# Linear attention: the squares added over heads by GpSimd, and one set of products with ones per token group

## The chip, the cores and the metric

One Trainium2 chip. Each of its 8 cores computes one sequence of the batch (2048 tokens x 1024 features) with the same program; nothing is exchanged between cores. The metric is the device time of the slowest core in microseconds.

## The reference, cut

A macaron layer: half a feed-forward layer (attention with mixtures of value and output experts), a gated linear attention, and the same feed-forward layer again.

```python
x = x + 0.5 * ffn(layernorm(x))      # switch-head attention, H=8, E=8
x = x + attn(layernorm(x))
x = x + 0.5 * ffn(layernorm(x))

def attn(x):                          # H=8 heads of 128
    q = silu(x @ Wq.T); k = x @ Wk.T; v = x @ Wv.T
    z = cumlogsumexp(k, axis=time); k = exp(k - z)
    g = shifted(z) - z
    o = scan(S = exp(g) * S + k v^T;  o = q S * scale)
    gate = x @ Wg1.T @ Wg2.T
    o = o * rsqrt(mean(o * o, over all 1024 features) + EPS) * g_norm_weight
    o = o * gate * sigmoid(gate)
    return o @ Wo.T
```

The mean of o * o runs over all eight heads, so one number per token is wanted from eight heads' squares.

## The kernel before

X (residual, f32) and the normalized, transposed activations XN (bf16) stay in SBUF. The linear attention runs in 16 units: unit u works on a pair of heads (u // 4) and a group of 512 tokens (u % 4); in a unit, z is the head of the pair, with features in the partitions and tokens in the columns. Within a unit TensorE weaves the projections of the next unit (key, query, value groups) between the four chunks of this unit's state recurrence. ScalarE squares each head's output out of PSUM into a bf16 tile (GOTM), which also frees the output bank. In the middle of the next unit TensorE reduces the squares over the partitions by products with a column of ones, eight of 128x1 (four token tiles, two heads), and VectorE adds the result to a running sum over the pairs of heads; after the last pair come Ln and Exp on ScalarE and the output projection. GpSimd does the weight loads in program order: in this stage it waits for weights that are used up, loads the next ones, and then loads the first weights of the second feed-forward layer.

Of the kernel before, what the change touches and what calls it, by code (L numbers as in the profile page):

```python
# [6 lines left out]
F32 = mybir.dt.float32  # L7
# [6 lines left out]
D = 1024  # L14
# [26 lines left out]
class Engine:  # L41
# [23 lines left out]
    "g1_ps", "g1_ev", "kp_ps", "qp_ps", "vp_ps", "gp_ps", "pq_ev", "vev",  # L65
    "ke", "kcp", "ksc", "kcy", "klz", "kiz", "qm",
    "sc_ps", "ptm", "oc_ps", "st_ps", "spb", "gb", "og", "gnws",
    "sqb", "sq_ps", "ssq", "iv", "ivl", "inv",
    "wo_ps", "wo_add",
)  # L70
DMA_SIGNALS = ("ident_in", "const_in", "landed0", "landed1", "landed2", "landed3", "gsc0", "gsc1", "gbc", "y_out",
# [249 lines left out]
def build_program():  # L321
# [26 lines left out]
    with stk:  # L348
# [37 lines left out]
        class S:  # L386
# [9 lines left out]
         S.g1_ps, S.g1_ev, S.kp_ps, S.qp_ps, S.vp_ps, S.gp_ps, S.pq_ev, S.vev,  # L396
         S.ke, S.kcp, S.ksc, S.kcy, S.klz, S.kiz, S.qm,
         S.sc_ps, S.ptm, S.oc_ps, S.st_ps, S.spb, S.gb, S.og, S.gnws,
         S.sqb, S.sq_ps, S.ssq, S.iv, S.ivl, S.inv,
         S.wo_ps, S.wo_add) = (  # L400
            Signal(stk.enter_context(nc.semaphore(n)), 1) for n in COMPUTE_SIGNALS)
        (S.ident_in, S.const_in, S.landed0, S.landed1, S.landed2, S.landed3, S.gsc0, S.gsc1, S.gbc, S.y_out,
# [144 lines left out]
        RSTD = VACC[:, 48:64]  # L547
        STATS = (VACC[:, 64:76], VACC[:, 76:88])
        GNWS = LNS[:, 8:16]
        SSQ = LNS[:, 16:32]  # L550
        INV = LNS[:, 32:48]
        GB = (SCR, SC2)
        GTB = GTM[:, :].bitcast(BF16)
# [7 lines left out]
        def EKS(u):  # L561
            return (EXPT, CTXH)[u % 2][:, :]

        def SQ(z):
            return GOTM[:, z * 512:(z + 1) * 512]

        def SPB(c):
            return GFMH[:, (c % 2) * 256:(c % 2 + 1) * 256]
# [214 lines left out]
        def pool_program(e):  # L783
            gp = Engine(e)

            def cast_piece(p):
                if p >= 4:
                    gp.wait_ge(S.landed[p % 4], p // 4)
                S.landed[p % 4].on(gp.e.dma_start(P.all[p][1], P.all[p][0]))

            def cast(name):
                for p in range(*P.groups[name]):
                    cast_piece(p)

            def wait_free(name):
                kind = name[0] if isinstance(name, tuple) else name
                if kind == "fv0":
                    h = name[2] - 2
                    if h < 0:
                        gp.wait_ge(S.wo_ps, 32 * name[1])  # L800
                    elif h == 0:
                        gp.wait_ge(S.v_ps, (FH(name[1], 0) * NT + NT) * 2)
                    else:
                        gp.wait_ge(S.o_ps, slot_done(name[1], 4 * h - 1))
                elif kind == "fo0" and name[2] == 0:
                    gp.wait_ge(S.wo_ps, 32 * name[1])
                elif kind == "fo0":
                    gp.wait_ge(S.v_ps, (FH(name[1], name[2]) * NT + NT) * 2)
                elif kind == "qk":
                    gp.wait_ge(S.qk_ps, FH(name[1], name[2]) * 8)  # L810
                elif kind == "wg1":
                    gp.wait_ge(S.qk_ps, H * 8)
                elif kind == "gw":
                    gp.wait_ge(S.v_ps, H * 32)
                elif kind == "wo0":
                    gp.wait_ge(S.o_ps, slot_done(0, NSL - 5))

            def mask_largest(f):
                gp.wait_ge(S.o_m1, f + 1)
                S.o_eq.on(gp.e.tensor_tensor(OGS, OGP, spread8(OM1), ALU.subtract))  # L820
                gp.wait_ge(S.o_eq, f + 1)
                n = S.o_mk.on(gp.e.tensor_scalar(OGS, OGS, 0.0, None, ALU.is_lt))
                gp.wait_ge(S.o_mk, n)
                S.o_mk.on(gp.e.tensor_tensor(OGS, OGS, OGP, ALU.mult))

            def output_gates(f):
                gp.wait_ge(S.o_m2, f + 1)
                S.o_ge.on(gp.e.tensor_tensor(OGS, OGP, spread8(OM2), ALU.subtract))
                gp.wait_ge(S.o_ge, f + 1)
                n = S.o_gp.on(gp.e.tensor_scalar(OGS, OGS, 0.0, None, ALU.is_ge))  # L830
                gp.wait_ge(S.o_gp, n)
                n = S.o_gp.on(gp.e.tensor_tensor(OGS, OGS, OGP, ALU.mult))
                gp.wait_ge(S.o_gp, n)
                gp.wait_ge(S.o_w, f * 4 + 4)
                S.ogate.on(gp.e.tensor_tensor(GOTM[:, :].rearrange("p (g e) -> p g e", e=8), OGS,
                                              spread8(OM1), ALU.mult))

            def combine_tokens(f, m, pair, name):
                a, b, op = {"S3": ("A11", "A21", ALU.subtract), "S4": ("A12", "S2", ALU.subtract)}[name]
                gp.wait_ge(S.gctx, SL(f, m) * 4 + 2 * pair + 2)  # L840
                if m > 1 or pair:
                    gp.wait_ge(S.o_ps, OC(f, ("w", *before_pair(m, pair), LAST_OF[name])))
                for source in (a, b):
                    if source in COMB:
                        gp.wait_ge(S.comb, (SEV(f, m) * 2 + pair) * 2 + COMB[source])
                S.comg.on(gp.e.tensor_tensor(tokens_part(name, pair), tokens_part(a, pair), tokens_part(b, pair), op))  # L846

            for f in range(2):
                if f == 1:
                    gp.wait_ge(S.vp_ps, NU * 2)  # L850
                    cast(("fv0", 1, 0))
                    cast(("fv1", 1, 0))
                    gp.wait_ge(S.gp_ps, NU * 2)
                    cast(("qk", 1, 0))
                    gp.wait_ge(S.oc_ps, NU * 2)
                    gp.wait_ge(S.spb, NU * 4)
                    cast(("fsel", 1))
                else:
                    for name in early[0]:
                        cast(name)  # L860
                for n in range(NSL):
                    names = slot_loads(f, n)
                    pieces = [p for name in names for p in range(*P.groups[name])]
                    starts = {P.groups[name][0]: name for name in names}
                    for t2 in range(NT):
                        if n == 0 and t2 == 7:
                            mask_largest(f)
                        if n == 0 and t2 == 11:
                            output_gates(f)
                        for at, g in slot_groups(n):  # L870
                            if at == t2 and g[0] == "comb" and g[3] in ("S3", "S4"):
                                combine_tokens(f, g[1], g[2], g[3])
                        for k, p in enumerate(pieces):
                            if (5 + k * 11 // len(pieces) if n > 1 else k * 16 // len(pieces)) == t2:
                                if n > 1:
                                    gp.wait_ge(S.s_ps, (SL(f, n) * NT + t2) + 1)
                                if p in starts:
                                    wait_free(starts[p])
                                cast_piece(p)
                if f == 0:  # L880
                    cast("wo1")
                    for idx in range(4, 12):
                        hp, kind = (idx - 4) // 3, (idx - 4) % 3
                        gp.wait_ge((S.kp_ps, S.qp_ps, S.vp_ps)[kind], (hp * 4 + 4) * 2)
                        cast(("gw", idx))


        def pe_program(e):
# [283 lines left out]
                freed[("t", 1)] = (S.spb, u * 4 + j + 1)  # L1172

            def squares(u):
                pe.wait_bank(freed, 2)
                for j in range(4):
                    for z in range(2):
                        pe.wait_ge(S.sqb, UZ(u, z) + 1)
                        last = mm(BSC[0][:, j:j + 1], SQ(z)[:, j * 128:(j + 1) * 128], ONESB[:, 0:1],
                                  j == 0 and z == 0, True)  # L1180
                S.sq_ps.on(last)
                freed[2] = (S.ssq, u + 1)

            def output_job(i, dh):
                n = i * 2 + dh
# [44 lines left out]
            def gla():  # L1230
                for u in range(NU):
# [11 lines left out]
                    else:  # L1243
                        output_tile(1)
                    chunk(u, 1)
                    if u > 0:
                        squares(u - 1)
                    if more:
                        query_group(u + 1, 0)
# [23 lines left out]
        def act_program(e):  # L1273
# [146 lines left out]
            def gla():  # L1420
                for u in range(NU):
# [15 lines left out]
                    for z in range(2):  # L1437
                        act.wait_ge(S.oc_ps, UZ(u, z) + 1)
                        act.wait_ge(S.og, UZ(u, z) + 1)
                        act.wait_ge(S.sq_ps, u)  # L1440
                        S.sqb.on(act.e.activation(SQ(z), BO[z], AF.Square, scale=SCALE_GLA))
                inverse(3)

# [15 lines left out]
        def dve_program(e):  # L1459
# [292 lines left out]
                S.spb.on(v.tensor_copy(SPB(u * 4 + j), BST[:, 0:256]))  # L1752

            def sum_squares(u):
                hp, q4 = u // 4, u % 4
                ssq = SSQ[:, q4 * 4:(q4 + 1) * 4]
                dve.wait_ge(S.sq_ps, u + 1)
                if hp == 0:
                    S.ssq.on(v.tensor_copy(ssq, BSC[0][:, 0:4]))
                else:  # L1760
                    dve.wait_ge(S.ssq, u - 3)
                    S.ssq.on(v.tensor_tensor(ssq, ssq, BSC[0][:, 0:4], ALU.add))
                if hp == 3:
                    dve.wait_ge(S.ssq, u + 1)
                    S.iv.on(v.tensor_scalar(INV[:, q4 * 4:(q4 + 1) * 4], ssq, 1.0 / D, EPS_GLA,
                                            ALU.mult, ALU.add))

            def output_add(i, dh):
                n = i * 2 + dh
# [36 lines left out]
            def gla():  # L1806
                for u in range(NU):
# [14 lines left out]
                    state_copy(u, 1)  # L1822
                    if more:
                        scan(u + 1, 1)
                    if u > 0:
                        sum_squares(u - 1)
                    if not more:
                        add_tile(2)
# [104 lines left out]
```

## Time and profile before

| | us |
|---|---|
| median of 3 timed runs | 2748.45 |
| lowest, highest | 2745.42, 3277.0 |
| profiled execution, time | 2742.4 |
| profiled execution, span of the slowest core | 2740.8 |
| TensorE busy, whole span | 2677.1 (98%) |
| VectorE, ScalarE, GpSimd busy, whole span | 1965.9, 877.0, 654.0 |
| 1340 to 1390 us (linear attention): TensorE, VectorE, ScalarE, GpSimd busy | 49.30, 37.25, 36.26, 9.09 |
| one gate multiply of VectorE (mean), one square of ScalarE (mean) | 0.743, 0.609 |
| end of the last unit's chunks on TensorE | 1481.3 |
| last products with ones on TensorE | start 1488.03, 0.41 |

The granted TensorE clock is 1.00 from 1260 to 1520 us. A unit of the linear attention takes about 13.1 us. Busy times of pipelined matmuls overlap, so what a matmul costs is read from the starts of its neighbours. Idle time of an engine other than TensorE costs nothing by itself in this stage.

### The profile page before, as it was taken

The numbers are of one execution on the slowest core, as the hardware profiler recorded it, in microseconds if no ns is written. First come the engines' busy times: TensorE is split into PE (matmuls) and PEld (weight loads), VectorE is DVE, ScalarE is ACT, GpSimd is POOL, SyncE is SP. The second block draws the span as 40 slices with busy tenths as digits, with TensorE's granted clock in tenths as the row PEclk, the third lists the DMA queues.
The fourth block names the chain that finished last, engine by engine and source line by source line (L and its number), as shares of the span: only waits on it lengthen the run. The fifth ranks groups of instructions, "written<-read, shape, count | busy, mean of one in ns | idle before, by whom it ended". The sixth has DMA issues, their size and how long they took to land.

```text
span 2740.8 us, 52872 instructions; the slowest of 8 cores (2735.8 to 2740.8 us)
## 1 busy us (share of the span) xinstructions
PE 2677.1 (98%) x16564; PEld 1399.9 (51%) x16564; DVE 1965.9 (72%) x4506; ACT 877.0 (32%) x1507; POOL 654.0 (24%) x882
## 2 busy tenths in 40 slices
PE   6999999999999999999999799999999999999999
PEld 5445455555555555545665444555555555555554
DVE  5876868677777768666777587676868786777764
ACT  4122222222222222345774412222222222222232
POOL 2322223222222231320201032222223222222120
PEclk8999999999999999999999999999999999999999
DMA  9153434342434341484624225333334343333034
GB/s 182 26 88 65 69 66 74 62 70 49 72 62 74 65 74 36 76 118 68 68 37 59 37 35 95 53 65 68 69 64 74 63 73 59 59 65 72 34 83 158
DMA packets 221675, 190.96 MB, mean 70 GB/s; under 512 B 135776, under 2 KB 208992, under 8 KB 213216
## 3 DMA queue, kind: packets, MB, share of 16 engines
q0 software_dynamic: 132224, 84.98, 25.2%
q1 hardware_dynamic: 87680, 99.70, 12.9%
q10 hardware_dynamic: 1504, 2.92, 0.4%
q8 instruction: 144, 2.36, 0.3%
q14 instruction: 123, 1.01, 0.1%
HBM read 245.47 MB, written 8.91 MB: 93 GB/s over the span
## 4 chain that ended last, share of the span: by engine, by line
PE 92%; DVE 2%; DMA 2%; issue 2%; ACT 1%; SPq 0%; DVEq 0%; ACTq 0%; POOL 0%; POOLq 0%
PE psp L898 74%; PE pbt L898 9%; PE psb L898 8%; DMA QKW<-fk_t 1%; DMA GFMH<-fsel_t 1%; DMA X<-x 0%; SPq L726 0%; DVE ARN L1620 0%; DMA XN<-WDF 0%; ACT SCR L1425 0%; DVE X L1674 0%; DVE VACC L1472 0%; DVE U L1733 0%; DVE VACC L1473 0%; PE pbt L910 0%
## 5 line engine op out<-in xcount | busy, mean ns | idle before, releaser
L1674 DVE TENSOR_TENSOR X<-psp,X 128x512 f32<-128x512 f32 x756 | 515.6, 688 | 110.2 <-PE psp L898 101.4
L1360 ACT ACTIVATE EXPT<-psb 128x512 bf16<-128x512 f32 x512 | 305.5, 597 | 882.9 <-PE psb L898 882.7
L1596 DVE SCALAR_TENSOR_TENSOR VACC<-psp,GTM,VACC 128x128 f32<-128x128 f32 x1536 | 439.1, 343 | 163.5 <-PE psp L898 161.0
L1360 ACT ACTIVATE CTXH<-psb 128x512 bf16<-128x512 f32 x512 | 305.7, 599 | 699.8 <-PE psb L898 699.3
L898 PE MATMUL psp<-WA,XN 128*128 128x512 bf16 (+1 forms) x1792 | 389.2, 364 | 2.6 <-ACT QH L1308 2.2
L898 PE MATMUL psp<-WB,XN 128*128 128x512 bf16 x1280 | 300.6, 379 | 0.0
L898 PE MATMUL psp<-ARN,XN 128*128 128x512 bf16 x1280 | 299.1, 379 | 0.6 <-DVE VACC L1596 0.6
L898 PEld LDWEIGHTS psp<-WA,XN 128*128 128x128 bf16 x1792 | 174.6, 98 | 171.7 <-issue 3.5
L1593 DVE TENSOR_SCALAR VACC<-psp,GTM 128x128 f32<-128x128 f32 x512 | 155.4, 345 | 138.3 <-PE psp L898 133.9
L898 PE MATMUL psp<-XN,QKW 128*128 128x512 bf16 x1024 | 242.4, 380 | 0.0
L898 PE MATMUL psp<-WB,ARN 128*128 128x512 bf16 x880 | 210.3, 379 | 4.4 <-DVE ARN L1620 3.4
L898 PE MATMUL psp<-WDF,SCR 128*128 128x512 bf16 x864 | 212.9, 379 | 0.4 <-DVE X L1674 0.4
L898 PEld LDWEIGHTS psp<-ARN,XN 128*128 128x128 bf16 x1280 | 125.2, 98 | 138.9 <-issue 0.9
L898 PEld LDWEIGHTS psp<-WB,XN 128*128 128x128 bf16 x1280 | 125.2, 98 | 137.3 <-issue 0.3
L898 PE MATMUL psb<-QH,U 128*128 128x512 bf16 x512 | 194.1, 379 | 0.3 <-ACT CTXH L1360 0.3
L898 PE MATMUL psb<-QH,KH 128*128 128x512 bf16 x512 | 193.8, 379 | 0.0
L846 POOL TENSOR_TENSOR SC<-ARN 128x512 bf16<-128x512 bf16 x108 | 129.4, 1198 | 228.7 <-DVE ARN L1620 138.3
L846 POOL TENSOR_TENSOR SC<-ARN,SCR 128x512 bf16<-128x512 bf16 x108 | 124.8, 1156 | 145.2 <-DVE SCR L1639 145.2
L1620 DVE TENSOR_TENSOR ARN<-CTXF,ARN 128x1024 bf16<-128x1024 bf16 x248 | 158.8, 684 | 0.2 <-issue 0.2
L898 PE MATMUL psp<-ARN 128*128 128x512 bf16 x624 | 153.9, 379 | 3.4 <-DVE ARN L1620 3.4
L898 PEld LDWEIGHTS psp<-XN,QKW 128*128 128x128 bf16 x1024 | 100.0, 98 | 108.2 <-issue 1.2
L898 PEld LDWEIGHTS psp<-WB,ARN 128*128 128x128 bf16 x880 | 85.1, 98 | 94.7 <-issue 6.4
(185 smaller groups left out, 3488.2 us busy)
## 6 DMA issues: line engine op xcount, KB each, us to landing
ARN<-gsc SPq DMA_DIRECT2D x64, 1024.0 KB, 6.6
WA<-fv POOLq DMA_DIRECT2D x96, 128.0 KB, 3.9
WB<-fo POOLq DMA_DIRECT2D x96, 128.0 KB, 4.1
ARN<-fo POOLq DMA_DIRECT2D x96, 128.0 KB, 4.4
ARN<-fv POOLq DMA_DIRECT2D x80, 128.0 KB, 4.1
WB<-fv POOLq DMA_DIRECT2D x80, 128.0 KB, 3.8
WA<-fo POOLq DMA_DIRECT2D x64, 128.0 KB, 4.1
y<-X SPq DMA_DIRECT2D x15, 512.0 KB, 7.6
```

The source lines that it names most:

```text
L846: S.comg.on(gp.e.tensor_tensor(tokens_part(name, pair), tokens_part(a, pair), tokens_part(b, pair), op))
L898: return pe.e.matmul(out, lhsT, rhs, start=start, stop=stop, skip_group_check=True)
L1360: S.es.on(act.e.activation(ES(r), BS[r % 2], AF.Exp, scale=SCALE_FFN))
L1593: S.vacc.on(v.tensor_scalar(acc, part, gcol, None, ALU.mult))
L1596: S.vacc.on(v.scalar_tensor_tensor(acc, part, gcol, acc, ALU.mult, ALU.add))
L1620: S.gctx.on(v.tensor_tensor(GCTX.rearrange("p (x t) -> p x t", x=E)[:, :, c], TURNED(n)[:, c].rearrange("p (o t) -> p o t", o=1).to_broadc ...
L1674: S.o_ev.on(v.tensor_tensor(x, PSB[BANK["w", m, pair, chain]], x, ALU.add))
```

## The change

ScalarE writes the squares in f32 to a region of WDF that is free in this stage, not in bf16 to GOTM. GpSimd keeps one f32 running sum tile per token group (128x512) and adds each head's squares to it: one addition in a unit of the first pair of heads, two in the others; the last addition writes bf16 into GOTM. Only in units 12 to 15 does TensorE reduce over the partitions: four products with ones instead of eight, once per token group. VectorE then makes the mean plus epsilon straight from PSUM. In units 0 to 11 neither the products nor VectorE's copy or add are left. The additions stand in GpSimd's program between its weight loads: unit u-1's additions are issued ahead of the loads that belong to unit u, and the last unit's additions ahead of the loads of the second feed-forward layer. In unit 0 ScalarE waits once, per head, for the transposes that read the region of WDF.

```diff
@@ -547,7 +547,6 @@
         RSTD = VACC[:, 48:64]
         STATS = (VACC[:, 64:76], VACC[:, 76:88])
         GNWS = LNS[:, 8:16]
-        SSQ = LNS[:, 16:32]
         INV = LNS[:, 32:48]
         GB = (SCR, SC2)
         GTB = GTM[:, :].bitcast(BF16)
@@ -561,8 +560,19 @@
         def EKS(u):
             return (EXPT, CTXH)[u % 2][:, :]
 
+        WDG = WDF[:, :].bitcast(F32)
+
         def SQ(z):
-            return GOTM[:, z * 512:(z + 1) * 512]
+            return WDG[:, (4 + z) * 512:(5 + z) * 512]
+
+        def SQSUM(q4):
+            return WDG[:, q4 * 512:(q4 + 1) * 512]
+
+        def SQT(q4):
+            return GOTM[:, (q4 % 2) * 512:(q4 % 2 + 1) * 512]
+
+        def SQA(u):
+            return 2 * u + 2 - min(u + 1, 4)
 
         def SPB(c):
             return GFMH[:, (c % 2) * 256:(c % 2 + 1) * 256]
@@ -835,6 +845,21 @@
                 S.ogate.on(gp.e.tensor_tensor(GOTM[:, :].rearrange("p (g e) -> p g e", e=8), OGS,
                                               spread8(OM1), ALU.mult))
 
+            def add_squares(u):
+                hp, q4 = u // 4, u % 4
+                total = SQSUM(q4)
+                gp.wait_ge(S.sqb, UZ(u, 1) + 1)
+                if hp == 0:
+                    wait_turned(gp, 1, 12 + q4)
+                    S.sqa.on(gp.e.tensor_tensor(total, SQ(0), SQ(1), ALU.add))
+                else:
+                    gp.wait_ge(S.sqa, SQA(u - 4))
+                    n = S.sqa.on(gp.e.tensor_tensor(total, total, SQ(0), ALU.add))
+                    gp.wait_ge(S.sqa, n)
+                    if hp == 3 and q4 > 1:
+                        gp.wait_ge(S.sq_ps, q4 - 1)
+                    S.sqa.on(gp.e.tensor_tensor(SQT(q4) if hp == 3 else total, total, SQ(1), ALU.add))
+
             def combine_tokens(f, m, pair, name):
                 a, b, op = {"S3": ("A11", "A21", ALU.subtract), "S4": ("A12", "S2", ALU.subtract)}[name]
                 gp.wait_ge(S.gctx, SL(f, m) * 4 + 2 * pair + 2)
@@ -879,10 +904,16 @@
                                 cast_piece(p)
                 if f == 0:
                     cast("wo1")
-                    for idx in range(4, 12):
-                        hp, kind = (idx - 4) // 3, (idx - 4) % 3
-                        gp.wait_ge((S.kp_ps, S.qp_ps, S.vp_ps)[kind], (hp * 4 + 4) * 2)
-                        cast(("gw", idx))
+                    for u in range(NU):
+                        if u > 0:
+                            add_squares(u - 1)
+                        if u % 4 == 2:
+                            for kind in range(3):
+                                idx = 4 + u // 4 * 3 + kind
+                                if idx < 12:
+                                    gp.wait_ge((S.kp_ps, S.qp_ps, S.vp_ps)[kind], (u + 2) * 2)
+                                    cast(("gw", idx))
+                    add_squares(NU - 1)
 
 
         def pe_program(e):
@@ -1172,14 +1203,13 @@
                 freed[("t", 1)] = (S.spb, u * 4 + j + 1)
 
             def squares(u):
+                q4 = u - 12
                 pe.wait_bank(freed, 2)
+                pe.wait_ge(S.sqa, SQA(u))
                 for j in range(4):
-                    for z in range(2):
-                        pe.wait_ge(S.sqb, UZ(u, z) + 1)
-                        last = mm(BSC[0][:, j:j + 1], SQ(z)[:, j * 128:(j + 1) * 128], ONESB[:, 0:1],
-                                  j == 0 and z == 0, True)
+                    last = mm(BSC[0][:, j:j + 1], SQT(q4)[:, j * 128:(j + 1) * 128], ONESB[:, 0:1], j == 0, True)
                 S.sq_ps.on(last)
-                freed[2] = (S.ssq, u + 1)
+                freed[2] = (S.iv, q4 + 1)
 
             def output_job(i, dh):
                 n = i * 2 + dh
@@ -1243,7 +1273,7 @@
                     else:
                         output_tile(1)
                     chunk(u, 1)
-                    if u > 0:
+                    if u > 12:
                         squares(u - 1)
                     if more:
                         query_group(u + 1, 0)
@@ -1437,7 +1467,9 @@
                     for z in range(2):
                         act.wait_ge(S.oc_ps, UZ(u, z) + 1)
                         act.wait_ge(S.og, UZ(u, z) + 1)
-                        act.wait_ge(S.sq_ps, u)
+                        act.wait_ge(S.sqa, SQA(u - 1) if u else 0)
+                        if u == 0:
+                            wait_turned(act, 1, 10 + z)
                         S.sqb.on(act.e.activation(SQ(z), BO[z], AF.Square, scale=SCALE_GLA))
                 inverse(3)
 
@@ -1752,18 +1784,10 @@
                 S.spb.on(v.tensor_copy(SPB(u * 4 + j), BST[:, 0:256]))
 
             def sum_squares(u):
-                hp, q4 = u // 4, u % 4
-                ssq = SSQ[:, q4 * 4:(q4 + 1) * 4]
-                dve.wait_ge(S.sq_ps, u + 1)
-                if hp == 0:
-                    S.ssq.on(v.tensor_copy(ssq, BSC[0][:, 0:4]))
-                else:
-                    dve.wait_ge(S.ssq, u - 3)
-                    S.ssq.on(v.tensor_tensor(ssq, ssq, BSC[0][:, 0:4], ALU.add))
-                if hp == 3:
-                    dve.wait_ge(S.ssq, u + 1)
-                    S.iv.on(v.tensor_scalar(INV[:, q4 * 4:(q4 + 1) * 4], ssq, 1.0 / D, EPS_GLA,
-                                            ALU.mult, ALU.add))
+                q4 = u - 12
+                dve.wait_ge(S.sq_ps, q4 + 1)
+                S.iv.on(v.tensor_scalar(INV[:, q4 * 4:(q4 + 1) * 4], BSC[0][:, 0:4], 1.0 / D, EPS_GLA,
+                                        ALU.mult, ALU.add))
 
             def output_add(i, dh):
                 n = i * 2 + dh
@@ -1822,7 +1846,7 @@
                     state_copy(u, 1)
                     if more:
                         scan(u + 1, 1)
-                    if u > 0:
+                    if u > 12:
                         sum_squares(u - 1)
                     if not more:
                         add_tile(2)
```

## Rows read from the trace of the kernel before

**Rows 1.** Timeline inside a unit, TensorE: start us, us, engine, line, operation.

```profile
1364.76 0.27 PE L898 MATMUL pbt<-VH,CTXF 128*128 128x128 bf16 x2
...
1365.08 1.89 PE L898 MATMUL psp<-XN,WA 128*128 128x512 bf16 x8
...
1367.02 0.28 PE L898 MATMUL pbt<-VH,CTXF 128*128 128x128 bf16 x2
...
1367.14 1.89 PE L898 MATMUL psp<-XN,WA 128*128 128x512 bf16 x8
```

**Rows 2.** GpSimd on f32 (tile GOTM): duration ns min/median/max, first and last start.

```profile
L835 POOL TENSOR_TENSOR GOTM<-ARN,SC x2: 1964/1966/1967, 130.6 to 1628.5; 128x1024 bf16<-128x1024 f32 x2
```

**Rows 3.** Timeline from 1465 us: GpSimd's loads, and TensorE's first selection product.

```profile
1465.34 1.08 POOL L789 DMA_DIRECT2D WA<-fv  x2 [49.92 <-PE pbt L898]
...
1487.68 1.10 POOL L789 DMA_DIRECT2D GFMH<-fsel_t  x2
...
1514.55 1.95 PE L898 MATMUL psp<-GFMH,XN 128*128 128x128 bf16 x32 [0.58 <-DVE X L1773]
```

More of the change, by code:

```diff
@@ L67 @@
     "sc_ps", "ptm", "oc_ps", "st_ps", "spb", "gb", "og", "gnws",
-    "sqb", "sq_ps", "ssq", "iv", "ivl", "inv",
+    "sqb", "sqa", "sq_ps", "iv", "ivl", "inv",
     "wo_ps", "wo_add",
@@ L398, in build_program @@
          S.sc_ps, S.ptm, S.oc_ps, S.st_ps, S.spb, S.gb, S.og, S.gnws,
-         S.sqb, S.sq_ps, S.ssq, S.iv, S.ivl, S.inv,
+         S.sqb, S.sqa, S.sq_ps, S.iv, S.ivl, S.inv,
          S.wo_ps, S.wo_add) = (
```

## The prediction

> Where the change acts, the linear attention stage, TensorE sets the time: it is busy 49.30 of 50 us, VectorE 37.25, GpSimd 9.09, at full granted clock. So only TensorE work that disappears, or a new wait of TensorE, counts.
>
> Removed: with the products with ones in between, the next key/query group starts 0.32 us after the state product; without them, 0.12 us [rows 1]. The eight products, shown as 163 ns each, thus cost about 0.20 us per unit because they overlap. Twelve sets vanish (2.4 us), and four sets halve (0.4 us): -2.8 us. VectorE loses twelve or more copies and adds of 0.15 us, which lie off the path.
>
> Added: one or two GpSimd adds per unit. A GpSimd multiply of 1,024 f32 columns took 1.97 us [rows 2], so I estimate 1.0 us for 512, 2.2 us for a unit with the handshake. The next squares come some 13 us later, so ScalarE does not wait. In the last unit the squares end at about 1484.3 us, the adds at 1486.5, and the product with ones stood at 1488.0: about 1.5 us to spare.
>
> Moved: GpSimd issues in program order, and the loads for the second feed-forward layer now stand behind the last addition. They began at 1465.34 [rows 3] and will begin near 1486.5, 21 us later. Their last issue, the selection weights at 1487.68 [rows 3], moves to about 1509 and lands 3 to 4 us after, at 1512 to 1513. TensorE used them at 1514.55 [rows 3], and would ask about 2.8 us earlier. I expect a wait of about 1 us there. Net: -2 us.
>
> The strongest way to slower: the moved loads meet the transposes of the third normalization, run slower by a third (8 us), and the start of the feed-forward layer waits with them: a loss of 9 to 10 us against 2.8 gained, about 2755 us.
>
> Contention between the f32 adds and VectorE is a smaller risk; the query product ends just before the scores that need it.
>
> I predict 2746.5 us, with a range from 2740 to 2755. Chances: faster by over 2% 0.01, within 2% 0.98, slower by over 2% 0.01.

## The result and the profile after

The changed kernel takes 1.0027 times as long as the kernel before (95% interval 1.002 to 1.0035), about 7.4 us more of 2744. The medians are 2752.16 and 2743.99 us. The ratios here and below leave out runs that a lower chip clock disturbed; the medians do not, so ratios are what is compared.

| profiled execution | before | after |
|---|---|---|
| span of the slowest core | 2740.8 | 2746.5 |
| median span of the 8 cores | 2738.75 | 2744.55 |
| TensorE busy | 2677.1 | 2681.9 |
| GpSimd busy | 654.0 | 692.2 |
| TensorE instructions | 16564 | 16452 |

TensorE has 112 instructions fewer and is busy longer. First the part that the change removes. This is the timeline of the kernel after, core 6, inside an ordinary unit (start us, us):

```profile
1373.84 1.89 PE L929 MATMUL psp<-XN,WA 128*128 128x512 bf16 x8
...
1375.79 0.28 PE L929 MATMUL pbt<-VH,CF 128*128 128x128 bf16 x2
1375.90 1.89 PE L929 MATMUL psp<-XN,WA 128*128 128x512 bf16 x8
```

From the start of the state product to the start of the next group of the projections it is 0.11 us here, against 0.32 us with eight products in between [rows 1]. Only 16 products with ones are left, and GpSimd has the additions. Tile GOTM of the kernel after, 1260 to 1490 us, and then tile WDF, GpSimd (duration ns min/median/max, first and last start):

```profile
L929 PE MATMUL psp<-ONESB,GOTM x16: 163/163/167, 1439.7 to 1484.0; 128*128 128x1 bf16 x16
```

```profile
L857 POOL TENSOR_TENSOR WDF<-WDF x12: 1267/1278/1338, 1328.8 to 1480.1; 128x512 f32<-128x512 f32 x12
L861 POOL TENSOR_TENSOR WDF<-WDF x8: 1263/1266/2011, 1330.2 to 1423.7; 128x512 f32<-128x512 f32 x8
L854 POOL TENSOR_TENSOR WDF<-WDF x4: 1265/1272/1726, 1272.5 to 1316.5; 128x512 f32<-128x512 f32 x4
```

An addition takes 1.27 us when nothing disturbs it, and up to 2.01 us otherwise. Now the loads of the second feed-forward layer, the selection weights (for choosing the experts) last, and what waits for them. This is the timeline of the kernel after, core 6, GpSimd and then TensorE; [rows 3] show the same place before:

```profile
1480.13 1.27 POOL L857 TENSOR_TENSOR WDF<-WDF 128x512 f32<-128x512 f32 x1 [16.21 <-ACT WDF L1473]
1481.61 1.27 POOL L861 TENSOR_TENSOR GOTM<-WDF 128x512 bf16<-128x512 f32 x1 [0.20 <-POOL WDF L857]
1482.82 2.19 POOL L799 DMA_DIRECT2D WA<-fv  x4
...
1508.13 1.08 POOL L799 DMA_DIRECT2D GFMH<-fsel_t  x2 [0.97 <-DMA QKW<-fq_t]
```

```profile
1483.88 0.24 PE L929 MATMUL psp<-ONESB,GOTM 128*128 128x1 bf16 x4
...
1509.04 0.61 PE L941 MATMUL pbt<-IDT,WDF 128*128 128x128 bf16 x8
1514.12 3.57 PE L929 MATMUL psp<-GFMH,XN 128*128 128x128 bf16 x32 [4.47 <-DMA GFMH<-fsel_t]
1517.49 4.68 PE L929 MATMUL psp<-WB,ARN 128*128 128x512 bf16 x16
1522.00 0.61 PE L941 MATMUL pbt<-IDT,WDF 128*128 128x128 bf16 x8
```

The loads start 1.06 us ahead of the last products with ones (1483.88), where before they started 22.7 us ahead of them. TensorE then waits 4.47 us for the selection weights, and the 32 selection products behind the wait take 3.57 us, not 1.95. In the kernel before, core 5, their successors start so:

```profile
1516.33 3.62 PE L898 MATMUL psp<-WB,ARN 128*128 128x512 bf16 x16
1519.79 0.61 PE L910 MATMUL pbt<-IDT,WDF 128*128 128x128 bf16 x8
```

The stretches of core 6 after the change tell why (length, then busy us of TensorE, its weight loads, VectorE, ScalarE and GpSimd, then granted clock, DMA share, GB/s):

```profile
1509.00:1514.00 5.00, 0.65 (x9) 0.43 (x7) 4.69 (x11) 0.58 (x1) 0.21 (x1) 0.88 1.19 177
1514.00:1517.50 3.50, 3.38 (x33) 3.41 (x34) 0.39 (x1) 0.00 (x0) 0.00 (x0) 0.50 0.02 5
1517.50:1522.00 4.50, 4.50 (x18) 1.83 (x17) 0.75 (x1) 0.59 (x1) 0.00 (x0) 0.76 0.00 0
1522.00:1530.00 8.00, 7.52 (x41) 3.48 (x39) 4.45 (x8) 0.98 (x2) 0.00 (x0) 1.00 0.00 0
```

The granted clock falls during the wait (0.88 on average), it is 0.50 of full speed, that is 1.2 GHz, for the selection products, and it is back at 1.00 from 1522.

The starts of the gate product (one per unit) and of the selection products in the traces divide the time by place. This table is worked out from them: medians of the 8 cores, in us. The right columns belong to the four experiments below.

| stretch | before | after | loads ahead | additions in time | both | late loads alone |
|---|---|---|---|---|---|---|
| units 0 to 2 | 46.24 | 46.47 | 46.76 | 46.54 | 46.55 | 46.26 |
| unit 3 | 13.15 | 13.49 | 13.88 | 13.11 | 13.27 | 13.20 |
| units 4 to 6 | 39.35 | 38.82 | 38.80 | 38.75 | 38.75 | 39.35 |
| unit 7 | 13.16 | 13.68 | 13.87 | 13.23 | 13.23 | 13.16 |
| units 8 to 10 | 39.36 | 38.89 | 38.86 | 38.75 | 38.75 | 39.35 |
| unit 11 | 13.15 | 14.79 | 14.74 | 13.38 | 13.15 | 13.15 |
| units 12 to 14 | 39.35 | 39.04 | 39.04 | 38.95 | 38.95 | 39.35 |
| unit 15 to first selection product | 50.00 | 54.59 | 50.15 | 53.92 | 49.80 | 53.42 |
| first to second selection product | 18.19 | 20.10 | 18.19 | 20.69 | 18.19 | 19.75 |

The change gains 0.53, 0.47 and 0.31 us in units 4 to 6, 8 to 10 and 12 to 14. It loses 0.34, 0.52 and 1.64 us in units 3, 7 and 11, 0.23 us in the first three units, and 4.59 + 1.91 = 6.5 us in the last two rows. The sum of the column differences is +7.9 us. The median spans differ by 5.8 us only, because in these two executions the median core reached unit 0 2.2 us earlier after the change (1255.9 against 1258.1 us), in a part of the program that the change leaves alone; behind the second selection product the two are equal within 0.1 us.

What units 3, 7 and 11 have in common: in each of units 2, 6 and 10 GpSimd issues weight loads whose waits reach into the next unit, and the additions stand behind them. Timeline of the kernel after, core 5, unit 11:

```profile
1412.67 0.71 POOL L799 DMA_DIRECT2D WA<-wv_t  x1 [1.60 <-DMA WA<-wq_t]
...
1413.40 1.28 POOL L857 TENSOR_TENSOR WDF<-WDF 128x512 f32<-128x512 f32 x1
1413.44 2.33 DVE L1765 TENSOR_TENSOR_SCAN U<-UNIT,U 128x512 f32<-128x512 f32 x1
...
1414.82 2.01 POOL L861 TENSOR_TENSOR WDF<-WDF 128x512 f32<-128x512 f32 x1
...
1415.69 1.42 DVE L1769 CAST EXPT<-U 128x512 bf16<-128x512 f32 x1
...
1417.10 0.41 DVE L1784 CAST GFMH<-pbt 128x256 bf16<-128x256 f32 x1
...
1417.65 0.22 PE L929 MATMUL psb<-QH,GFMH 128*128 128x128 bf16 x1 [0.80 <-DVE GFMH L1784]
```

The additions meet the scan, which takes 2.33 us (1.23 undisturbed), and the cast, which takes 1.42 us (0.40). VectorE's copy of the recurrence's state (GFMH) behind them comes late, and TensorE waits 0.80 us for it. In units 3, 7 and 11 the additions start 4 to 9 us after the start of the unit, elsewhere within 1.5 us of it.

### The profile page after: what moved, and what is told of

Its sections match the earlier page's. It is cut to its first block, busy times and chain, and to the rows that moved or that the text cites. A ratio compares the mean times of both kernels' runs of the same rounds, so it can differ in the third digit from the quotient of the medians.

```text
span 2746.5 us, 52662 instructions; the slowest of 8 cores (2740.1 to 2746.5 us)
## 1 busy us (share of the span) xinstructions
PE 2681.9 (98%) x16452; PEld 1399.8 (51%) x16452; DVE 1970.0 (72%) x4490; ACT 876.6 (32%) x1507; POOL 692.2 (25%) x910
## 4 chain that ended last, share of the span: by engine, by line
PE 91%; DVE 3%; issue 2%; DMA 2%; ACT 1%; DVEq 0%; POOL 0%; ACTq 0%; POOLq 0%; SPq 0%
PE psp L929 73%; PE pbt L929 9%; PE psb L929 8%; DMA WA<-fv 1%; DMA X<-x 1%; DVE VACC L1504 0%; ACT WDF L1318 0%; DVE ARN L1652 0%; PE pbt L941 0%; DMA CTXF<-CTXH 0%; DVE VACC L1505 0%; ACT SCR L1455 0%; DVE X L1706 0%; DMA XN<-WDF 0%; DVE U L1765 0%
```

## Experiments

The theory: two places in GpSimd's program order carry the loss. The loads of the second feed-forward layer are late because they stand behind the last additions, and the additions of units 2, 6 and 10 are late because they stand behind weight loads. The rival: the additions themselves cost the time, by contention wherever they run. All four kernels ran on one chip beside the kernel before, in five rounds.

### Loads ahead of the last additions

```diff
                 if f == 1:
                     gp.wait_ge(S.vp_ps, NU * 2)
                     cast(("fv0", 1, 0))
                     cast(("fv1", 1, 0))
+                    add_squares(NU - 1)
                     gp.wait_ge(S.gp_ps, NU * 2)
                     cast(("qk", 1, 0))
...
-                    add_squares(NU - 1)
```

> The changed kernel with one thing altered: GpSimd issues the value weights of the second feed-forward layer ahead of the last unit's additions, and its query, key and selection weights behind them. Theory (late loads are the main loss): the 4.5 us wait of TensorE for the selection weights goes, and with it the stretch at the 1.2 GHz clock behind it. From the last unit to the first selection product it takes 49.6 to 49.9 us instead of 54.6, and from the first to the second selection product 18.2 instead of 20.1. The time falls by 6 to 7 us against the changed kernel, to between 1 us below and 2 us above the kernel before. Units 3, 7 and 11 stay as long as in the changed kernel (13.5, 13.7, 14.8 us). Rival (the additions themselves, by contention on GpSimd and VectorE, carry the loss): the time stays 5 us or more above the kernel before.

Measured: 1.0009 times the kernel before (0.9998 to 1.002), about +2.5 us, so 4.9 us less than the changed kernel; the intervals of the two (0.9998 to 1.002, and 1.002 to 1.0035) meet at 1.002. In the traces the two rows at the end of the table are back at 50.15 and 18.19. Units 3, 7 and 11 stayed long. The waits of TensorE from 1480 to 1560 us, core 0, no longer name the selection weights:

```profile
PE psp L929 <- DMA XN<-WDF: 2.7, 1, 2.7
PE psp L929 <- ACT QH L1338: 1.6, 2, 0.8
PE psp L929 <- DVE X L1797: 1.6, 2, 1.0
PE psp L929 <- POOL GOTM L861: 0.9, 1, 0.9
```

The last line is new: here the second addition of unit 15 comes 0.9 us late for the products with ones (0.2 to 1.2 us on five of the eight cores). The gain is a little below the 6 to 7 us expected. Whether the whole is still slower than before the timed runs leave open, as their interval holds 1; in the traces the three long units keep it about 2.3 us longer.

### Additions of units 2, 6 and 10 in time

```diff
-                        if u > 0:
+                        if u > 0 and u % 4 != 3:
                             add_squares(u - 1)
...
-                                    cast(("gw", idx))
+                                    if kind == 1:
+                                        first, end = P.groups["gw", idx]
+                                        for p in range(first, first + 2):
+                                            cast_piece(p)
+                                        add_squares(u)
+                                        for p in range(first + 2, end):
+                                            cast_piece(p)
+                                    else:
+                                        cast(("gw", idx))
+                            if u == 14:
+                                add_squares(u)
```

> The changed kernel with the other thing altered alone: the additions of units 2, 6 and 10 stand between the second and the third piece of the value projection's weights, not behind all loads, so they run right after the squares at the start of the next unit. Theory of the late loads: units 3, 7 and 11 fall from 13.5, 13.7 and 14.8 us to about 13.0 each, 2.5 to 3 us in all, and the rest stays; the time is 4.5 to 5.5 us above the kernel before. Rival (contention between additions and VectorE anywhere in the unit is the cost): the units stay long wherever the additions stand. Second rival (these units are long because TensorE waits for the key transpose, which the weight loads hold up): they stay long too, with a wait for that transpose.

Measured: 1.0023 (1.0013 to 1.0032), about +6.3 us; the interval reaches down to 3.6 us and holds the 4.5 to 5.5 us expected. In the table units 3, 7 and 11 fall by 0.38, 0.45 and 1.41 us, 2.2 us in all, and the end stays as bad as in the changed kernel. So the length of these units hangs on where the additions stand, not on their being there. The second rival holds for a part: on some cores TensorE still waits for the key transpose (by DMA), on core 4 of this kernel 1.3 us in two waits, and there units 3 and 11 still take 13.6 and 14.0 us. The kernel before shows such a wait as well, on one core, 0.8 us. The waits are not the whole: on the four cores of the changed kernel that have none of them in unit 11, the unit still takes 13.8 to 14.9 us, against 13.15 before.

### Both

The two edits together.

> Both orders altered: additions of units 2, 6, 10 early, value weights of the second feed-forward layer ahead of the last additions. If the two places account for the whole loss, what is left is the work taken from TensorE: twelve sets of 0.20 us and four half sets, 2.4 to 2.8 us below the kernel before. If a loss that is spread over all units were hidden beneath, it would be equal to the kernel before or slower.

Measured: 0.9997 (0.9987 to 1.0007), about -0.8 us: no difference from the kernel before that the measurement shows, although the interval holds the 2.4 to 2.8 us that were expected. The stretch table puts the gain at 1.3 us. Timeline of this kernel, core 5, unit 11:

```profile
1407.33 1.33 POOL L857 TENSOR_TENSOR WDF<-WDF 128x512 f32<-128x512 f32 x1 [1.86 <-ACT WDF L1483]
1407.45 0.68 DVE L1790 CAST VH<-pbt 128x512 bf16<-128x512 f32 x1
1408.05 1.28 DVE L1845 TENSOR_TENSOR GTM<-psp,TRIU 128x512 bf16<-128x512 f32 x2
1408.80 1.26 POOL L861 TENSOR_TENSOR WDF<-WDF 128x512 f32<-128x512 f32 x1
...
1411.20 1.23 DVE L1775 TENSOR_TENSOR_SCAN U<-UNIT,U 128x512 f32<-128x512 f32 x1
1412.34 0.40 DVE L1779 CAST EXPT<-U 128x512 bf16<-128x512 f32 x1
```

But for 0.2 us at the end of a query product, the additions now meet VectorE work that reads PSUM, which keeps its 0.68 us and its 1.28 us for two; the scan and the cast come later and are at 1.23 and 0.40.

About half of what is missing from the expected gain is in units 0 to 2, which are 0.31 us longer than before where 0.4 us less was due. In unit 1 the addition of unit 0 starts together with the query product. Kernel after, core 6:

```profile
1272.46 2.35 DVE L1776 TENSOR_TENSOR QH<-QH,U 128x512 bf16<-128x512 bf16 x2
1272.54 1.73 POOL L854 TENSOR_TENSOR WDF<-WDF 128x512 f32<-128x512 f32 x1 [41.76 <-ACT WDF L1473]
...
1274.96 0.38 PE L929 MATMUL psp<-QH,CTXH 128*128 128x128 bf16 x4 [0.81 <-DVE QH L1776]
```

The two query products take 2.35 us together, elsewhere 1.28 us, and TensorE waits 0.81 us. Core 1 of the kernel with both edits shows the same pair (2.36 us) and a wait of 0.8 us, and on five of its eight cores the wait is 0.5 to 0.8 us. On the other three unit 0 takes 1 us more instead (19.2 against 18.2 us); that occurs on 10 of the 32 cores of the four kernels with additions and on 1 of 16 without, and its cause stays open. No run moved this addition.

### Late loads alone

```diff
-                    gp.wait_ge(S.vp_ps, NU * 2)
+                    gp.wait_ge(S.wo_ps, 11)
                     cast(("fv0", 1, 0))
```

This is the kernel before with this edit only.

> The kernel before, unchanged but for one wait: GpSimd starts the loads of the second feed-forward layer only when TensorE has finished the first half of output tile 5, near 1486.4 us instead of 1465.3, the place relative to TensorE's work that they have in the changed kernel (there 1.1 us ahead of the last products with ones). No additions on GpSimd. Theory (late loads): TensorE waits 4 to 5 us for the selection weights and then runs some us at 1.2 GHz; the time is 5.5 to 7.5 us above the kernel before. Rival (the additions by contention, or the f32 tiles, are what costs): within 2 us of the kernel before.

Measured: 1.002 (1.0011 to 1.003), about +5.5 us, at the lower end of the 5.5 to 7.5 us expected. Core 4, GpSimd's first load and TensorE:

```profile
1483.97 1.08 POOL L789 DMA_DIRECT2D WA<-fv  x2 [71.22 <-PE psp L898]
...
1484.91 0.41 PE L898 MATMUL psp<-ONESB,GOTM 128*128 128x1 bf16 x8
...
1517.50 3.57 PE L898 MATMUL psp<-GFMH,XN 128*128 128x128 bf16 x32 [6.64 <-DMA GFMH<-fsel_t]
```

The loads start 0.94 us ahead of the last products with ones, where the changed kernel has 1.06. They reproduce the wait and the slow products behind it with no addition on GpSimd. This wait is the longest of the eight cores; the others wait 1.7 to 5.6 us. The medians are 53.42 and 19.75 us in the table's last rows, +3.4 and +1.6 us.

## Why the prediction was wrong

The prediction said 2 us faster (2746.5 us, with a range of 2740 to 2755 that held the time, as its upper end was the price of a case in which the moved loads run slower); the kernel became about 7.4 us slower. **The main cause is the order of GpSimd's program: the last unit's additions delay the loads of the second feed-forward layer by 21.6 us, measured against TensorE's last products with ones; TensorE then waits for the selection weights, the last of these loads (4.5 us on the slowest core, 2.6 to 6.0 us on the eight), and works behind the wait at a granted clock of 0.50.** With the value weights alone, the first of these loads, put ahead of the additions the kernel went from 1.0027 to 1.0009 times the time of before, 4.9 of the 7.4 us. The intervals of these two meet at 1.002, but the traces show the place: from the last unit to the second selection product it takes 6.5 us more than before in the changed kernel, and 0.15 us more with these loads ahead. The old kernel with nothing but these loads held back became 1.002 times as long (1.0011 to 1.003), 5.5 us.

**The saving of TensorE was right where nothing else acts.** The prediction took 0.20 us for eight products with ones, by the starts of their neighbours and not by the 163 ns that each shows. In the changed kernel three undisturbed units (4 to 6) take 38.82 us instead of 39.35, and 38.75 when, besides the value weights, the additions of units 2, 6 and 10 stand earlier too, between two pieces of the weight loads: 0.18 to 0.20 us per unit.

**The time of an addition was low.** It was scaled from a multiply of 1,024 columns to 1.0 us for 512, and a pair to 2.2 us. One took 1.27 us and a pair 2.75 us from the start of the first to the end of the second. The products with ones did not wait for it: in the last unit the second addition ended at 1482.88, 1.0 us ahead of them, where 1.5 us were forecast. The missing 0.5 us went into the start of the loads behind it.

**The term of the late loads had the right mechanism and the wrong size.** The prediction saw that the loads move behind the additions and that TensorE would wait for the selection weights, and it made of 21 us of delay a wait of about 1 us. This is the step that failed: the wait was 4.5 us. Even the 1 us came from a slip in the sum. It let TensorE reach the selection products 2.8 us earlier, but left the additions and the loads, which follow TensorE's work, at their old times. Counted from the last products with ones its own terms put the last issue at 20.8 us and the weights at 23.8 to 24.8 us, and TensorE asks for them at 25.9 us: no wait.

What made one was three terms that were too small: the later start by 0.5 us, the pace of the loads, and the time from the last issue to the data. The start moved by 21.6 us in all. But the last load was issued 24.6 us later, because the queue ran slower: 25.3 us from the first to the last issue, 22.3 before. In its new place it shares the DMA engines with the transposes of the third normalization (the one ahead of the second feed-forward layer). This is the DMA view of the kernel after, core 6, from 1482.8 to 1509.2 us (packets, MB, share of 16 engines):

```profile
q0 software_dynamic: 4093, 2.54, 82.3%
q1 hardware_dynamic: 2116, 0.53, 18.4%
```

Before, in the stretch of the same loads (1465.3 to 1489 us, core 5), the transposing queue has no line and the loads are alone:

```profile
q0 software_dynamic: 3980, 2.52, 86.2%
```

The first selection product started 6.0 us after the start of the last issues (1508.13 to 1514.12), where 3 to 4 us were assumed; the two loads of selection weights took 4.8 us from issue to landing in the median, and 4.1 us before. These three, 0.5 + 3.0 + 2 to 3 us, less the 1.1 to 2.1 us of slack in the prediction's own terms, make 4.3 of the 4.5 us of wait. On one of the eight cores the transposes themselves, and not the weights, are named as the last to land (5.2 us of wait). The prediction named this slowing as its strongest way to a slower kernel, with 8 us of it and 2755 us; a slowing of 3 us came about, and with the two other terms it was enough. The old kernel with only these loads held back shows it too, with no addition on GpSimd: 25.0 us from the first to the last issue on one core, with the transposing queue at 15.1%. That the transposes cause the slower pace is read from the queues' shares, and no run removed them.

**A consequence was not in the sum.** The prediction priced the wait and not what follows it. TensorE did nothing for 4.5 us, and by the end of that time the granted clock was down to 0.50, the 1.2 GHz level: the 32 selection products started 3.37 us before their successor, not 1.78, and the 16 output products behind them took 4.51 us from start to start, not 3.46. That is 2.6 us more on this core and 1.9 us in the median of the cores. The Trainium skill, page "TensorE: Matmul & The Clock Gate", section "What's actually happening", describes these two levels, with the lower one after idle time and the upper one after sustained work; the trace agrees, 0.50 behind the wait and 1.00 when TensorE had been busy again.

**Contention was called the smaller risk, put at nothing in the sum, and only one of its forms was looked at.** The prediction took the additions to follow the squares at once. Those of units 2, 6 and 10 are held up by weight loads that wait for earlier loads, and run 4 to 8 us later, on top of VectorE's scan and cast: 2.33 us instead of 1.23, and 1.42 instead of 0.40. Units 3, 7 and 11 became 0.34, 0.52 and 1.64 us longer. With these additions moved between two pieces of the loads, these units lost 2.2 us in all in the traces; the time of that kernel by itself was 1.0023 times the time of before, too near to the 1.0027 for the timed runs to tell apart. Together with the loads moved ahead it is 0.9997 against 1.0009 for the loads alone, and these intervals overlap, so this part rests on the traces. A part of these units' length is TensorE's wait for the DMA transpose of the keys, up to 1.1 us on a core of the changed kernel; a wait of 0.8 us for it occurs before the change too, and its share stays open. It is not the whole: four cores have no such wait in unit 11, and there the unit takes 13.8 to 14.9 us, not 13.15.

**What the change is worth with both placements changed:** 0.9997 times the kernel before (0.9987 to 1.0007). The 2.8 us of saved TensorE work come down to about 1.3 us in the traces, and 0.8 us, not told from zero, in the timed runs, since on five of eight cores the second unit loses 0.5 to 0.8 us to a query product that the first addition slows, and single units still keep a part of their saving back (in unit 7 TensorE waits 0.45 us for ScalarE).

## What to carry to other kernels

Before work goes to an engine that also issues loads, list what stands behind it in program order: an addition that must wait for the last unit's data holds back every load after it, and a load that waits for an earlier one holds back the additions. When a load on a slack of a few us is moved, price it with the traffic of its new place, and add to the wait the clock that TensorE loses after it. Additions on GpSimd cost nothing where VectorE read from PSUM at that time; they slowed its scan, its f32 cast and its products of two SBUF tiles.

## What the runs showed of the hardware

An addition of GpSimd (128x512 f32) and some VectorE operations on SBUF data hold each other up. Beside an addition the scan of two SBUF inputs went from 1.23 to 2.33 us, the f32 to bf16 cast from 0.40 to 1.42 us, and two bf16 query products from 1.28 to 2.35 us together, so each lost 1.0 to 1.1 us; the addition went from 1.27 to 1.73 and 2.01 us. In the same kernels the cast from PSUM (0.68 us) and the product of PSUM with the mask (1.28 us for two) did not change beside an addition. Nor did the statistics that VectorE takes of one f32 tile in SBUF (one SBUF input; kernel after, core 6, inside an addition):

```profile
1481.61 1.27 POOL L861 TENSOR_TENSOR GOTM<-WDF 128x512 bf16<-128x512 f32 x1 [0.20 <-POOL WDF L857]
...
1481.96 0.68 DVE L1505 BATCH_NORM_STATS2 VACC<-X 128x6 f32<-128x512 f32 x1
```

The Trainium skill, page "SBUF — State Buffer", section "Who interferes with whom", states that VectorE with two SBUF inputs, or in a mode that uses both of its ports, contends with a GpSimd instruction that reads SBUF, and that with at most one SBUF input outside these modes it does not. The rows agree for the scan and the query products, which have two SBUF inputs, and for the work that was left alone; in which mode the cast ran no row shows.
